# Attention row sums moved from TensorE to VectorE block turns, with a spread through DRAM and a third result bank

## The diff under test

TensorE's two matmuls for each unit are gone. VectorE folds `acc` onto itself, turns each 32x32 block of the 128x512 (`transpose`), sums the 32 columns of each block (to 128x16), copies the four groups of 32 partitions side by side, sums the four, takes the reciprocal of 32x16, turns that 32x32 block, and a DMA stores 16x32 numbers to DRAM (`rs_d`). A second DMA reads the 512 numbers back into all 128 partitions (`rinv`, two buffers), and the product with the result bank comes after. The bank that held the sums becomes a third result bank, and the product stands two thirds of a slot later in VectorE's order (6 fills behind the slot s + 4, was 0.1). Both DMAs are issued by the SyncE queue, which also issues the key/value, weight and activation transfers, in a fixed order.

```diff
--- before.py
+++ after.py
@@ -75,6 +75,7 @@
     kv_d = dram("kv_d", [4, 128, NG, 1024], BF16, "Internal")
     q_d = dram("q_d", [NB * 16, 128, 512], BF16, "Internal")
     xn_d = dram("xn_d", [NB, 128, NCH, 512], BF16, "Internal")
+    rs_d = dram("rs_d", [NB * 16, 16, 32], F32, "Internal")
     act_d = dram("act_d", [NB, 128, NDC, 512], BF16, "Internal")
 
 
@@ -86,8 +87,8 @@
     last = [s == NS - 1 or steps[s + 1][0] != steps[s][0] for s in range(NS)]
     end_of = [s for s in range(NS) if last[s]]
     RATE = (GU + NB * DOWN) * 0.88 / NS
-    NSLOT = NS + 3
-    spos = [int((s + 1) * RATE) for s in range(NSLOT + 2)]
+    NSLOT = NS + 2
+    spos = [int((s + 1) * RATE) for s in range(NSLOT + 6)]
     masks_to = []
     for s in range(NS):
         masks_to.append((masks_to[-1] if s else 0) + (steps[s][5] >= 0))
@@ -177,8 +178,11 @@
         s_kv = sems("kvc_in", NKVR)
         s_qi = sems("q_in", NQR)
         s_s, s_exp, s_mk, s_sum = sem("score_mm"), sem("exp_done"), sem("masked"), sem("summed")
-        s_pv, s_f, s_hi, s_hl = sem("pv_mm"), sem("folded"), sem("sum_hi"), sem("sum_hilo")
-        s_l, s_ri, s_nm = sem("rowsum_mm"), sem("rowsum_rcp"), sem("attn_norm")
+        s_pv, s_f, s_nm = sem("pv_mm"), sem("folded"), sem("attn_norm")
+
+        s_ft, s_fr, s_fc = sem("sums_turned"), sem("sums_of_32"), sem("sums_aside")
+        s_l, s_ri, s_rt2 = sem("rowsum"), sem("rowsum_rcp"), sem("rcp_turned")
+        s_rst, s_rbc = sem("rcp_store"), sems("rcp_in", 2)
         s_ast = sems("attn_store", 2)
         s_aost = sems("act_store", NB)
         s_in = sems("chunks_in", NSLOTS)
@@ -200,7 +204,7 @@
 
         pq, prt, pcb = [b32[0], b32[1], b32[7], b32[4]], b32[2], b32[3]
 
-        psS, psO, psL = two, [b32[2], b32[3]], b32[4]
+        psS, psO = two, [b32[2], b32[3], b32[4]]
         psG, psU = [b32[5], b32[6]], b32[7]
 
 
@@ -218,7 +222,6 @@
             return nc.alloc_sbuf_tensor_at(name, [128, cols], dt, offset=where).ap()
 
         idb = put("idb", 128, BF16)
-        ones_b = put("ones_b", 128, BF16)
         ones_f = put("ones_f", 128, F32)
         msk = put("msk", 128, BF16)
         c_shift = put("c_shift", 1, F32)
@@ -277,10 +280,13 @@
         assert over[0] <= shared
         esb = [put(f"esb{i}", 1024, BF16, at3) for i in range(NE)]
         acc = put("acc", 1024, F32, at3)
-        fold = put("fold", 512, F32, at3)
-        hi = put("hi", 512, BF16, at3)
-        lo = put("lo", 512, BF16, at3)
-        rinv = put("rinv", 512, F32, at3)
+        turned = put("turned", 512, F32, at3)
+        of32 = put("of32", 16, F32, at3)
+        aside = put("aside", 64, F32, at3)
+        rows = put("rows", 16, F32, at3)
+        rcp = put("rcp", 32, F32, at3)
+        rcpt = put("rcpt", 32, F32, at3)
+        rinv = [put(f"rinv{i}", 512, F32, at3) for i in range(2)]
         ast = [put(f"ast{i}", 512, BF16, at3) for i in range(2)]
         at4 = [at3[0]]
 
@@ -475,7 +481,9 @@
             for u in range(NQR, NU):
                 todo.append((spos[end_of[u - NQR]] + 1, "q", u))
             for u in range(NU):
-                todo.append((spos[end_of[u] + 4] + 4, "ast", u))
+                todo.append((spos[end_of[u] + 2] + 6, "sums", u))
+                todo.append((spos[end_of[u] + 3] + 6, "rcp", u))
+                todo.append((spos[end_of[u] + 5] + 4, "ast", u))
             for n in range(NP):
                 todo.append((up_end(n) + 8, "ao", n))
             for i in range(QUADS * NB):
@@ -483,7 +491,7 @@
                 if 8 * q < NK:
                     ready = up_end(NB * (8 * q + 7) + blk) + 40
                 else:
-                    ready = spos[end_of[16 * blk + 8 * (q - NK // 8) + 7] + 4] + 30
+                    ready = spos[end_of[16 * blk + 8 * (q - NK // 8) + 7] + 5] + 30
                 if i < FREE:
                     free = 0
                 elif i < NSLOTS:
@@ -510,6 +518,17 @@
                     load_kv(i)
                 elif kind == "q":
                     load_q(i)
+                elif kind == "sums":
+                    e.wait_ge(s_rt2, i + 1)
+                    e.dma_start(out=rs_d[i], in_=rcpt[0:16, :]).then_inc(s_rst, 16)
+                elif kind == "rcp":
+
+                    e.wait_ge(s_rst, 16 * (i + 1))
+                    if i >= 2:
+                        e.wait_ge(s_nm, i - 1)
+                    e.dma_start(out=rinv[i % 2][:, :],
+                                in_=bass.AP(rs_d.tensor, 512 * i, [[0, 128], [1, 512]])
+                                ).then_inc(s_rbc[i % 2], 16)
                 elif kind == "ast":
                     e.wait_ge(s_nm, i + 1)
                     e.dma_start(out=act_d[i // 16][:, NK + i % 16, :],
@@ -630,7 +649,7 @@
 
             def broadcast(blk):
                 e.wait_ge(s_dg, blk + 1)
-                e.wait_ge(s_set, 4)
+                e.wait_ge(s_set, 3)
                 if blk:
                     e.wait_ge(s_cb, blk)
                 e.matmul(pcb, ones_f[:, :], dg[:, :], start=True, stop=True).then_inc(s_cbm, 1)
@@ -686,24 +705,16 @@
                 e.wait_ge(s_exp, s + 1)
                 if a >= 0:
                     e.wait_ge(s_mk, masks_to[s])
-                if first[s] and u >= 2:
-                    e.wait_ge(s_nm, u - 1)
+                if first[s] and u >= 3:
+                    e.wait_ge(s_nm, u - 2)
                 kv = kvr[s // 2 % NKVR]
                 for j in range(2):
                     t = 2 * half + j
-                    mm = e.matmul(psO[u % 2][:, c0:512],
+                    mm = e.matmul(psO[u % 3][:, c0:512],
                                   kv[:, 512 + 128 * t:512 + 128 * t + 128],
                                   esb[s % NE][:, 512 * j + c0:512 * j + 512],
                                   start=(first[s] and j == 0), stop=(last[s] and j == 1))
                 mm.then_inc(s_pv, 1)
-
-            def row_sums(u):
-                e.wait_ge(s_hl, u + 1)
-                e.wait_ge(s_set, 4)
-                if u:
-                    e.wait_ge(s_ri, u)
-                e.matmul(psL, ones_b[:, :], hi[:, :], start=True, stop=False)
-                e.matmul(psL, ones_b[:, :], lo[:, :], start=False, stop=True).then_inc(s_l, 1)
 
             done = 0
             slot = 0
@@ -715,8 +726,6 @@
                         scores(slot)
                     if 2 <= slot <= NS + 1:
                         values(slot - 2)
-                    if slot >= 3 and last[slot - 3]:
-                        row_sums(steps[slot - 3][0])
                     slot += 1
 
             for n in range(NP):
@@ -773,7 +782,6 @@
         def _(e):
             e.memset(c_shift[:, :], ESHIFT).then_inc(s_set, 1)
             e.memset(c_eps[:, :], 1e-5).then_inc(s_set, 1)
-            e.memset(ones_b[:, :], 1.0).then_inc(s_set, 1)
             e.memset(ones_f[:, :], 1.0).then_inc(s_set, 1)
 
 
@@ -899,6 +907,7 @@
 
             stage2_done(e)
             e.wait_ge(s_msk, 16)
+            e.memset(rcp[:, :], 1.0).then_inc(s_set, 1)
 
             def mask(s):
                 u, blk, h, kg, half, a = steps[s]
@@ -914,7 +923,7 @@
                     e.wait_ge(s_mk, masks_to[s])
                 if first[s]:
                     if u:
-                        e.wait_ge(s_f, u)
+                        e.wait_ge(s_ft, u)
                     e.tensor_copy(acc[:, :], esb[s % NE][:, :]).then_inc(s_sum, 1)
                 else:
                     e.wait_ge(s_sum, s)
@@ -922,26 +931,51 @@
                                     ADD).then_inc(s_sum, 1)
 
             def fold_sums(u):
+
+
                 e.wait_ge(s_sum, end_of[u] + 1)
-                if u:
-                    e.wait_ge(s_hl, u)
-                e.tensor_tensor(fold[:, :], acc[:, 0:512], acc[:, 512:1024], ADD).then_inc(s_f, 1)
+                e.tensor_tensor(acc[:, 0:512], acc[:, 0:512], acc[:, 512:1024],
+                                ADD).then_inc(s_f, 1)
                 e.wait_ge(s_f, u + 1)
                 if u:
+                    e.wait_ge(s_fr, u)
+
+                e.transpose(turned[:, :], acc[:, 0:512]).then_inc(s_ft, 1)
+                e.wait_ge(s_ft, u + 1)
+                if u:
+                    e.wait_ge(s_fc, u)
+                e.reduce_sum(of32[:, :], view(turned, 0, [(32, 16), (1, 32)]),
+                             axis=AX).then_inc(s_fr, 1)
+                e.wait_ge(s_fr, u + 1)
+                if u:
                     e.wait_ge(s_l, u)
-                e.tensor_copy(hi[:, :], fold[:, :]).then_inc(s_hi, 1)
-                e.wait_ge(s_hi, u + 1)
-                e.tensor_tensor(lo[:, :], fold[:, :], hi[:, :], SUB).then_inc(s_hl, 1)
-
-            def normalise(u):
+                for i in range(4):
+                    op = e.tensor_copy(aside[0:32, 16 * i:16 * i + 16],
+                                       of32[32 * i:32 * i + 32, :])
+                op.then_inc(s_fc, 1)
+                e.wait_ge(s_fc, u + 1)
+                if u:
+                    e.wait_ge(s_ri, u)
```

(20 more changed lines are left out.)

## What the kernel has to compute

```python
xn = _layernorm(x)                                   # x: 2 x 8192 x 2048
# attention: 16 heads of 128, 4 key/value heads, rope, causal
scores = jnp.einsum('bkgqd,bksd->bkgqs', qg, k) * scale
attn = jax.nn.softmax(scores + causal, axis=-1)
out = jnp.einsum('bkgqs,bksd->bkgqd', attn, v)       # then @ Wo
# FFN: shared 8192 wide, plus a routed one 1024 wide, times a weight per token
shared = _mlp(x, sh_gate, sh_up, sh_down)
routed = _mlp(x, r_gate, r_up, r_down) * comb_w[:, None]
x = x + attention(xn) + (shared + routed)(xn)
```

## Where the time went without the edit

| what | value |
|---|---|
| median of 3 runs | 4919.43 us (4916.2 to 5072.92) |
| profiled execution: time, span of its slowest core | 4916.07 us, 4914.5 us |
| granted TensorE clock, mean of each core | 0.998 to 0.999 |
| TensorE (PE) busy | 4865.1 us, 99% of the span, 24008 matmuls |
| VectorE (DVE) busy | 2748.3 us, 56% |
| ScalarE (ACT) busy | 1647.4 us, 34% |
| chain of waits that ended last | PE 98%, DMA 2%, DVE 0% |
| PE's own waits from 600 us to 4900 us | 1.8 us on L817 (once), 0.3 us on L907 (once) |
| PE busy from 720 to 1400, 1400 to 2000, 2000 to 2700, 2700 to 3400, 3400 to 4100, 4100 to 4560 us | 677.86 of 680; all of each of the others |
| DVE busy in the same stretches | 464.71 of 680, 369.60 of 600, 414.67 of 700, 430.23 of 700, 327.84 of 700, 204.59 of 460 |
| key/value load, 256 KB, issue to landing | 3.9 us median |

### Its profile

The page is one execution under the profiler, slowest core; times in us unless marked ns, Lnnn a source line. Parts: engine busy times, 40 slices in busy tenths (PEclk is TensorE's granted clock), DMA queues, the critical chain, the costliest instruction groups (busy, mean ns, idle before and its releaser), DMA issues.

```text
span 4914.5 us, 74331 instructions; the slowest of 8 cores (4910.1 to 4914.5 us)
## 1 busy us (share of the span) xinstructions
PE 4865.1 (99%) x24008; PEld 2278.6 (46%) x24008; DVE 2748.3 (56%) x3801; ACT 1647.4 (34%) x1843; POOL 107.8 (2%) x164
## 2 busy tenths in 40 slices
PE   7999999999999999999999999999999999999999
PEld 3444444444444444444444444444444444444444
DVE  6877587776666665555655565665444444444000
ACT  5554002333333333334334334343333333332000
POOL 0000000000000000000000000000000000000000
PEclk9999999999999999999999999999999999999999
DMA  9887644665656556555543333335556655755654
GB/s 262 249 250 200 181 96 102 129 143 123 137 112 127 130 118 134 112 119 122 122 112 95 99 90 91 92 88 191 178 181 200 228 183 180 245 179 170 219 179 148
DMA packets 346324, 751.32 MB, mean 153 GB/s; under 512 B 119136, under 2 KB 180704, under 8 KB 302688
## 3 DMA queue, kind: packets, MB, share of 16 engines
q1 hardware_dynamic: 325216, 612.34, 40.2%
q0 software_dynamic: 20736, 134.23, 17.0%
HBM read 769.52 MB, written 142.61 MB: 186 GB/s over the span
## 4 chain that ended last, share of the span: by engine, by line
PE 98%; DMA 2%; DVE 0%; SPq 0%; issue 0%; ACT 0%; POOL 0%; DVEq 0%; ACTq 0%; POOLq 0%
PE bank L762 25%; PE bank L741 20%; PE bank L729 20%; PE bank L679 9%; PE bank L694 9%; PE bank L597 4%; PE bank L585 4%; PE bank L651 4%; DMA wvb<-wv 1%; PE bank L568 1%; DMA kv_d<-kvt 0%; DMA xbuf<-xb 0%; PE bank L706 0%; PE bank L705 0%; PE bank L625 0%; DMA q_d<-qst 0%
## 5 line engine op out<-in xcount | busy, mean ns | idle before, releaser
L1090 ACT ACTIVATE esb<-bank,c_shift 128x1024 bf16<-128x1024 f32 (+7 forms) x1280 | 1233.7, 964 | 2257.2 <-PE bank L679 1655.7
L921 DVE TENSOR_TENSOR acc<-acc,esb 128x1024 f32<-128x1024 f32 (+7 forms) x1216 | 1248.2, 1027 | 656.1 <-ACT esb L1090 589.4
L762 PE MATMUL bank<-slot,ring 128*128 128x512 bf16 x5632 | 1277.9, 379 | 0.0
L741 PE MATMUL bank<-xn,ring 128*128 128x512 bf16 x4608 | 1110.9, 379 | 0.0
L729 PE MATMUL bank<-xn,ring 128*128 128x512 bf16 x4608 | 1110.6, 379 | 0.0
L762 PEld LDWEIGHTS bank<-slot,ring 128*128 128x128 bf16 x5632 | 549.4, 98 | 649.9 <-issue 0.2
L741 PEld LDWEIGHTS bank<-xn,ring 128*128 128x128 bf16 x4608 | 447.8, 98 | 513.2
L729 PEld LDWEIGHTS bank<-xn,ring 128*128 128x128 bf16 x4608 | 447.6, 98 | 509.9
L679 PE MATMUL bank<-qt,kvr 128*128 128x512 bf16 (+7 forms) x2560 | 666.2, 342 | 1.9 <-DVE qst L817 1.8
L694 PE MATMUL bank<-esb,kvr 128*128 128x512 bf16 (+7 forms) x2560 | 666.3, 342 | 0.3 <-DVE esb L907 0.3
L679 PEld LDWEIGHTS bank<-qt,kvr 128*128 128x128 bf16 x2560 | 250.3, 98 | 304.4 <-issue 2.8
(11 more groups left out here) (66 smaller groups left out, 1499.6 us busy)
## 6 DMA issues: line engine op xcount, KB each, us to landing
kvr<-kv_d SPq DMA_DIRECT2D x640, 256.0 KB, 3.9
ring<-wdo_b SPq DMA_DIRECT2D x122, 1024.0 KB, 5.7
ring<-wgu POOLq DMA_DIRECT2D x72, 1024.0 KB, 11.4
xbuf<-xb SPq DMA_DIRECT2D x64, 1024.0 KB, 9.0
ring<-wdo_b SPq DMA_DIRECT2D x61, 768.0 KB, 4.3
slot<-act_d SPq DMA_DIRECT2D x44, 1024.0 KB, 12.9
act_d<-ao SPq DMA_DIRECT2D x288, 128.0 KB, 3.4
wdo_b<-wdo POOLq DMA_DIRECT2D x32, 1024.0 KB, 18.6
```

The costliest lines, as they stand in the source:

```text
L741: mm = e.matmul(psU, ring[w % NRING][:, D + c * 128:D + (c + 1) * 128], xn[blk][:, c * 512:(c + 1) * 512], start=(c == 0), stop=(c == NCH ...
L762: mm = e.matmul(psG[j % 2], ring[w % NRING][:, (i - lo_c) * 128:(i - lo_c + 1) * 128], slots[g % NSLOTS][:, (i % 8) * 512:(i % 8) * 512 + ...
L921: e.tensor_tensor(pair(acc, s), pair(acc, s), pair(esb[s % NE], s), ADD).then_inc(s_sum, 1)
L1090: e.activation(pair(esb[s % NE], s), view(psS, c0, [(512, 2), (1, 512 - c0)]), AF.Exp, bias=c_shift[:, :], scale=SCALE).then_inc(s_exp, 1)
```

## Measured

The edit cost 1.9% of the run time.

The change made the kernel slower: the ratio to the kernel before is 1.0188, 95% interval 1.0155 to 1.0221. The forecast was 4897 us with a range up to 4924.

A forecast was written before the change was run, and what follows sets the result against it. TensorE was taken to bound the stretch from 720 to 4560 us, so only its removed work and new waits count: 4919.4 - 27.5 for the matmuls + 5 for waits = 4897 us, range 4886 to 4924.

The forecast's parts named there:

- The gain: On TensorE: two row-sum matmuls removed for each of 64 units, 0.43 us together, 27.5 us, all on the path.
- VectorE's own work: On VectorE: 3.36 us reciprocal goes, turn and sum at 0.69 us, eight small steps added; busy time falls about 2 us a unit.
- The block of fold, turns and sums: On VectorE: fold to second turn becomes one block of some 5 us; up results read late, a few waits below 1 us.
- the waits for the transfers: At VectorE's product: two transfers of about 3 us roughly fit three 3 us slots; all new waits set at 5 us.
- The way to the other side: Broadcast regularly late, VectorE stands still, TensorE loses 1.5 us a unit: 68 us, near 4988 us; slower by over 2%: 0.03.
- The chances: For the whole kernel: faster by over 2% 0.01, within 2% 0.96, slower by over 2% 0.03.

## Review

### Why the prediction was wrong

**The cause of the loss.** VectorE works in a fixed order, and the change puts into it a wait for two DMAs in a row: the store of the reciprocals to DRAM and the broadcast that reads them back. They land too late: in the changed kernel VectorE stood idle 342.2 us in 59 waits, up to 15.0 us, ahead of the product with the result bank. Behind the product stood the masks of the next scores and the read of the single up bank. TensorE's own waits from 720 to 4700 us grew from 2.1 to 96.7 us, 86.4 of them for those two. With the product reading constants, both transfers still made but VectorE not waiting for them, the ratio to the kernel before was 0.9938 instead of 1.0188, which is 2.5% or 123 us, and TensorE's waits were 2.7 us. So that wait is the whole loss.

**The gain was sized right.** The prediction took two matmuls of 0.43 us together for each of 64 units, 27.5 us, all on the path. The kernel before with only these left out ran at a ratio of 0.9946 (0.9904 to 0.9988), fastest run 4890.13 for 4916.69 us: 26.6 us.

**VectorE's own work was sized about right.** A turn of 128x512 took 711 ns and the sum 686 ns, for 693 forecast; the small steps 163 to 247 ns, for 190 or less, so some were above it. VectorE's busy time fell by 1.9 us a unit (2748.3 to 2625.8 us), for about 2 forecast. The block of fold, turns and sums did hold VectorE for 4.5 us (807.30 to 811.81 in one unit), but with the block in place and the wait taken out TensorE's waits were 2.7 us for 2.1 before.
The Trainium skill, "VectorE: DVE Perf Modes", section "The three transpose paths", says that VectorE turns 32x32 blocks only. The trace agrees: to bring the four groups of 32 partitions together the kernel runs four copies of 163 ns and a second sum of 247 ns for each unit.

**The step that failed: the waits for the transfers, put at 5 us in all.** The prediction set two landings of about 3 us against three slots of 3 us, a slot being the time from one step of scores to the next, and got a wait of a microsecond or two that TensorE would seldom feel. In place of the 5 us the runs show 127.9 us (the span of the changed kernel's slowest core, 5016.5 us, less the 4888.6 us of the kernel before without the two matmuls). Three things were wrong with the step.

First, the room and the path were both mis-sized. Three slots is the distance from the fold to the product, and the block of some 5 us behind the fold, which the prediction had itself worked out, takes up half of it. In the changed kernel VectorE came to the product 5.1 us after the last turn in the median (mean 5.4), not 9. The path from there was 9.8 us in the median (mean 10.8), not 6: the store's median landing was 3.6 us and the broadcast's 4.1, and both have long tails. So VectorE waited in nearly every unit. The store reached 14.2 us and the broadcast 15.8. The prediction had quoted a store of the kernel before that ranged from 1.7 to 15.1 us, but did not put the range into the sum. It is the tail that TensorE pays for: VectorE waited over 5 us in 30 of the 64 units, and each of TensorE's waits over 0.6 us, but for the one at 765 us that the kernel before has too, came within 5 us behind one of these.

Second, the tail has a cause that could be read before: GpSimd issues a 1 MB gate and up tile and a copy of the down weights as a pair, 48 times from 798 to 2594 us in the changed kernel, 34 to 46 us apart; the kernel before does the same up to 2505 us. In the changed kernel's trace one pair went out at 832.10 and 832.62, and the store of 2 KB issued at 836.45 landed 14.2 us later. From 836 to 845 us the DMA engines were busy 0.99 of the time (length; PE, PEld, DVE, ACT, POOL busy; granted clock, DMA share, GB/s):

```profile
836.00:845.00 9.00, 8.95 (x46) 4.40 (x46) 4.20 (x8) 2.79 (x5) 0.00 (x0) 1.00 0.99 155
```

Without those copies the waits of VectorE from 720 to 2700 us fell from 249.4 to 114.6 us, and the ratio to 0.9993. That most of the lateness up to 2700 us comes from the copies is shown by this; by what sharing inside the DMA engines they cause it was not measured. One long store, of the 61st unit, isn't theirs: it took 14.0 us in the changed kernel at 4344 us and 15.1 us in the kernel without copies, among SyncE's own loads of weights, keys and values (the DMA engines were busy 0.99 of the 13 us before it in the changed kernel). Whether those made it late was not tested.
The Trainium skill, "DMA: Bandwidth & Descriptors", section "Issuing engines are not separate DMA queues", says that transfers started by different engines run on the same 16 DMA engines and interleave. By that, a small store from SyncE's queue gets no path of its own beside GpSimd's, and the trace agrees: the landing of 14.2 us came while GpSimd's two were under way.

Third, a stall of TensorE costs more than its length, and the sum had no term for it. After one wait of 8.75 us, the granted clock was 0.53 in a stretch of 6 us, and TensorE started 18 matmuls there for 32 in the next 6 us. Of the 127.9 us, 94.6 are the growth of TensorE's waits (96.7 - 2.1), and 33.3 remain. The granted clock accounts for them: on this core the share of the full clock that was not granted, added up over the time from 720 to 4700 us, is worth 51.2 us, 18.0 of them inside TensorE's waits and 33.2 outside. In the kernel before without the matmuls it is 0.0. On the other seven cores waits and clock together come within 6 us of the growth of the span.
The Trainium skill, "TensorE: Matmul & The Clock Gate", section "HAM oscillation — how this bites in real kernels", describes the same pattern: waits for DMA let the clock fall, and the work after each starts slow. The trace agrees, though here TensorE waited for VectorE and only VectorE for the DMA: the clock was 0.53 in the 6 us from 856 and 1.00 in the next.

**The way to the other side was named right and weighed wrong.** The prediction gave as its strongest counter a broadcast that lands late, with VectorE standing still and up banks and masks late, at 1.5 us a unit and 4988 us. That is what happened, at (127.9 / 64) 2.0 us a unit. The range ended at 4924 us and left no room for it. The chances could not speak of it either: 4988 us would be 1.4% slower, and the measured 1.9% lies like the forecast within 2%, where the prediction had put 0.96.

**Position or length?** With the product four slots (about 12 us) later and every instruction kept, VectorE's wait fell to 24.8 us, TensorE's waits to 12.1 us on the core read, and the ratio to 1.0023 (0.9974 to 1.0072). So position repairs most, and still does not show the gain: three round trips of the first block of queries, 17 to 22 us from the store's issue to the broadcast's landing, outlast even that.

### What to carry to other kernels

When a DMA round trip is put into an engine that works in a fixed order, first count the room from the moment the data is ready, with the engine's own work in between taken off: here it was 5 us and not 9. Then price the round trip by the longest landings that the trace shows for such a transfer, not by the median alone, against that room and the time until something behind the wait is needed by the engine that sets the time. Look for the bursts of the other queues and ask whether the wait falls beside them. Before matmuls are taken from a full TensorE, compare what they cost (here 0.43 us a unit) with what a single stall costs, its length and the half clock after it: here one long landing ate the gain of twenty units.

### What the runs showed of the hardware

A VectorE turn of 128x512 f32 in 32x32 blocks takes 711 ns, about as long as an addition of that size (692 ns). The reciprocal took 163 ns for 128x1, 178 for 128x4, 241 for 32x16 and 3355 for 128x512, so here it went with the elements of one partition. A store of 2 KB in the changed kernel and one of 128 KB in the kernel before have nearly the same spread of landings, 1.5 to 14.2 us and 1.7 to 15.1 us: size did not protect the small one. TensorE's waits of up to 8.75 us, 96.7 us in all, took another 33 us through the lower clock behind them.
